# Attention loop on eight cores: products two pairs behind their scores, inserted work behind the product

### What is the reference?

```python
# x: (1, 2048, 128), 16 heads of 8
h = _layernorm(x) * (1 + ca) + sa
v = _log_map_approx(mu, h)                       # row by row
q, k, vv = v @ Wq.T, v @ Wk.T, v @ Wv.T          # split into heads
gh = dynamic_metric(h, mu, W1, b1, W2, b2)       # split into heads
sc = einsum('bhqd,bhkd->bhqk', q * gh, k) / sqrt(8)
out = einsum('bhqk,bhkd->bhqd', softmax(sc), vv) @ Wo.T
x = x + ga * _project_static(_project_static(mu) + out * 0.1)
h = _layernorm(x) * (1 + cb) + sb
x = x + gb * ((silu(h @ wg.T) * (h @ wu.T)) @ wd.T)
```

### Which lines change?

The product of a pair is issued two pairs behind its score (`LAG = 2`), there are six probability buffers in place of four, and an insert is issued behind the product of its iteration instead of ahead of it. At the end of the loop the first placing stands ahead of the last product, as before. Score operands, the three score slots and the waits inside `score`, `product` and `insert` are the same.

```diff
-PROBS = 4
+PROBS = 6
+LAG = 2
@@
-                for pair in range(STEPS // 2 + 1):
+                for pair in range(STEPS // 2 + LAG):
                     if pair < STEPS // 2:
                         score(p, pair)
-                        if p == 0:
-                            insert(pair)
-                    if pair == STEPS // 2:
+                    if pair == STEPS // 2 + LAG - 1:
                         place(p, 0)
-                    if pair:
-                        product(p, pair - 1)
+                    if pair >= LAG:
+                        product(p, pair - LAG)
+                    if pair < STEPS // 2 and p == 0:
+                        insert(pair)
```

### What did one profiled run look like?

The page is one execution under the profiler, slowest core; times in us unless marked ns, Lnnn a source line. Parts: engine busy times, 40 slices in busy tenths (PEclk is TensorE's granted clock), DMA queues, the critical chain, the costliest instruction groups (busy, mean ns, idle before and its releaser), DMA issues.

```text
span 122.2 us, 3636 instructions; the slowest of 8 cores (116.5 to 122.2 us)
## 1 busy us (share of the span) xinstructions
PE 106.1 (87%) x1506; PEld 57.0 (47%) x1508; DVE 70.0 (57%) x290; ACT 74.9 (61%) x94; POOL 21.7 (18%) x22
## 2 busy tenths in 40 slices
PE   5799989894999999999999899999998986859940
PEld 1144636432445555544556444556545444315740
DVE  6287678998267785347776332473912017985630
ACT  4012644614778878898878798878899994003200
POOL 8940470004322003500003500000000000040000
PEclk9999999999599999999999999999999999998699
DMA  4338700113555014200022300025100000000010
GB/s 65 65 92 219 274 0 0 46 40 65 126 127 155 3 38 102 46 3 5 0 48 60 69 5 0 5 43 109 25 5 0 5 0 0 5 0 3 0 32 19
DMA packets 7142, 5.82 MB, mean 48 GB/s; under 512 B 1092, under 2 KB 6484, under 8 KB 7124
## 3 DMA queue, kind: packets, MB, share of 16 engines
q1 hardware_dynamic: 6836, 5.43, 18.6%
q10 hardware_dynamic: 288, 0.14, 0.6%
HBM read 2.73 MB, written 0.13 MB: 23 GB/s over the span
## 4 chain that ended last, share of the span: by engine, by line
PE 49%; ACT 15%; DVE 12%; DMA 7%; SPq 6%; issue 3%; POOL 3%; DVEq 0%
PE ps L524 18%; ACT probs L402 14%; PE ps L540 14%; PE ps L626 4%; DMA cols<-columns_dram 4%; SPq L256 3%; PE ps L421 3%; PE ps L557 3%; SPq L261 2%; PE ps L462 2%; PE ps L456 2%; DMA K_op<-k_parts 2%; DMA Q_op<-shift_bf 1%; POOL pair_root L321 1%; DVE junk L928 1%
## 5 line engine op out<-in xcount | busy, mean ns | idle before, releaser
L402 ACT ACTIVATE probs<-ps 128x1024 f32<-128x1024 f32 x64 | 62.2, 1021 | 13.9 <-PE ps L524 12.9
L540 PE MATMUL ps<-probs,V_op 128*32 128x256 f32 x512 | 35.1, 393 | 0.5 <-ACT probs L402 0.5
L524 PE MATMUL ps<-Q_op,K_op 32*128 32x256 bf16 x768 | 27.4, 274 | 4.0 <-ACT probs L402 2.9
L524 PEld LDWEIGHTS ps<-Q_op,K_op 32*128 32x128 bf16 x768 | 17.8, 94 | 18.8 <-issue 15.0
L421 PE MATMUL ps<-ones_bf 128*128 128x512 bf16 x72 | 20.5, 429 | 3.1 <-DVE ones_bf L663 1.5
L540 PEld LDWEIGHTS ps<-probs,V_op 128*32 128x32 f32 x512 | 13.5, 110 | 13.7 <-issue 4.7
L421 PEld LDWEIGHTS ps<-ones_bf 128*128 128x128 bf16 x74 | 7.6, 108 | 13.0 <-issue 3.8
L321 POOL TENSOR_TENSOR small<-small,half 128x4 f32<-128x4 f32 x4 | 4.0, 1008 | 38.8 <-DVE small L710 38.8
L341 POOL TENSOR_TENSOR tail_small<-tail_small,half 128x2 f32<-128x2 f32 x1 | 0.8, 801 | 37.1 <-DVE tail_small L956 37.1
L321 POOL TENSOR_TENSOR pair_root<-pair_in,half 128x8 f32<-128x8 f32 x4 | 6.5, 1636 | 4.7 <-DVE pair_in L725 4.7
L777 DVE COPY V_op<-ps 128x256 f32<-128x256 f32 (+1 forms) x7 | 3.2, 461 | 4.9 <-PE ps L462 4.9
(11 more groups left out here) (147 smaller groups left out, 110.4 us busy)
## 6 DMA issues: line engine op xcount, KB each, us to landing
K_op<-k_parts SPq DMA_DIRECT2D x24, 64.0 KB, 2.2
x_tm<-x_dram SPq DMA_DIRECT2D x4, 256.0 KB, 5.2
Q_op<-q_parts SPq DMA_DIRECT2D x12, 48.0 KB, 2.0
K_op<-k_parts SPq DMA_DIRECT2D x3, 128.0 KB, 2.6
wmod_sb<-wmod_dram SPq DMA_DIRECT2D x1, 256.0 KB, 5.7
w_att_sb<-w_att_dram SPq DMA_DIRECT2D x1, 192.0 KB, 5.0
wg_f<-wgt_dram SPq DMA_DIRECT2D x1, 192.0 KB, 3.3
wu_f<-wut_dram SPq DMA_DIRECT2D x1, 192.0 KB, 3.3
```

What stands on the lines that cost most here:

```text
L402: act.activation(probs[:, j % PROBS, :], score_slot(j), ACT.Exp).then_inc(S["exped"], 1)
L524: ins = pe.matmul(score_slot(2 * pair + i // 2)[:, i % 2, QT * k:QT * (k + 1)], K_op[rows, b, g, P * (t + k):P * (t + k + 1)], Q_op[rows, ...
L540: ins = pe.matmul(sums(g)[32 * i:32 * (i + 1), :], V_op[:, kt, VW * h:VW * h + 32], probs[:, (2 * pair + i // 2) % PROBS, at:at + QT], sta ...
```

### How fast was the old version?

| | |
|---|---|
| time, median of 3 | 122.14 us (119.93 the lowest) |
| profiled execution, span of the slowest core (core 4) | 122.2 us |
| spans of the eight cores | 116.5 to 122.2 us |
| TensorE matmul busy | 106.1 us (87%) |
| ScalarE busy | 74.9 us (61%) |
| of it the 64 exponentials, L402 | 62.2 us, 1021 ns each |
| VectorE busy | 70.0 us (57%) |
| first and last start of the exponentials | 29.1 and 100.1 us |

### Did it help?

The kernel now needs 11.0% more time.

The changed kernel took 134.39 us (median; 132.73 to 136.02) against 121.66 us for the kernel before in the same session. The ratio is 1.1103, 95% interval 1.0944 to 1.1261: slower by 9.4 to 12.6%. The profiled execution spans 132.5 us.

The account below looks back on a forecast made before the run. ScalarE was taken to bound pairs without an insert, TensorE the 18 with one. From 120 to 122 us, plus 11 to 12 us (about 11 in inserted pairs, 0.5 to 1 at the end), it forecast 132.3 us, range 128.5 to 135.5.

Parts of the forecast that it names:

- The copy is uncovered: Attention loop, 18 pairs with an insert: no product hides VectorE's copy of the insert's bank; about 11 us lost.
- The size per insert: From insert to next score: 0.74 us until the copy, 0.42 copy, 0.1 hand-over; 1.26 us in place of 0.63.
- The deduction of 0.4 us for the first insert of each block: First insert of each of three blocks: it already waits a little, so some 0.4 us comes off the 11.3 us.
- the hand-over: Between the end of VectorE's bank copy and the next score: an estimated 0.1 us per insert.
- The longer lag buys nothing in the loop: Pairs without an insert: ScalarE sets about 2.02 us a pair; scores still need a slot only an exponential frees.
- The end: Loop's end: two products before the placing move it to about 101.0, the last product to 101.5; 0.5 to 1 us lost.
- The way to no loss: Inserted pairs: scores a pair ahead would cover the bank's wait, 2.4 to 2.1 us, near 118 us; three slots forbid it.
- The clock: Whole kernel, risk upward: the new idle gaps could lower the granted clock; no size given.

### Why was the prediction right?

It forecast a loss of about 11 us in the inserted pairs and 0.5 to 1 us at the end, 132.3 us with a range of 128.5 to 135.5; the kernel took 134.39 us, 12.7 us over the 121.66 us of the kernel before. The traces place 11.9 us of it in the inserted pairs and 0.5 us behind the loop. The main cause of the loss is the one it named, and it is shown: **the insert was moved behind the product, so that no TensorE work is left to hide VectorE's copy of the insert's PSUM bank, for which the next score waits.** With the insert moved and the lag left at one pair the kernel took 134.07 us, 10.1% over the kernel before (9.2 to 11.0%); with the lag at two pairs and the insert ahead of the product it took 123.37 us, 1.2% over (0.5 to 2.0%).

- *The copy is uncovered.* In the changed kernel a key insert starts at 45.95, the copy runs from 46.69 to 47.11, and the score starts at 47.26, with 0.61 us of idle TensorE released by the copy. Before, a product ran for 1.0 us between a key insert and the next score, while the copy was made. Doubling the copy tells this apart from an effect of TensorE's order or clock: in the changed kernel it added 5.9 us to the three stages with inserts (141.55 us in all), in the kernel before, with the insert ahead of the product, 0.7 us, and no difference in the time (ratio 0.9957, 0.9875 to 1.0040). With half of the product behind the insert the added time of the stages fell from 11.9 to 4.1 us.
- *The size per insert.* The prediction took 1.26 us from insert to next score in place of 0.63, 0.63 us more, of it an estimated 0.1 us from the copy's end to the score. The traces show 0.15 us there, so 1.31 us and 0.68 us more. All 18 inserts were priced by a key insert. The transposes' inserts are shorter, 0.37 us, but so is their round trip, 1.05 us, and the difference is again 0.68 us; that this comes out was not worked out ahead. The deduction of 0.4 us for the first insert of each block holds: the three first pairs grew by 0.53, 0.58 and 0.58 us, 0.35 us less in sum than three others. Eighteen times 0.68 us less 0.35 us are the 11.9 us of the stages, where the prediction had about 11 us. The one term that was too small is the hand-over.
- *The longer lag buys nothing in the loop.* The prediction said that ScalarE sets the pace where nothing is inserted and that three score slots keep scores from running ahead. It holds: six pairs without an insert took 12.31 us in every variant, 2.05 us a pair where it had 2.02, and the inserted stages took 14.03 and 14.05 us with either lag when the insert stood ahead of the product. Only with the insert behind the product does the lag help, 0.15 us in a stage of six pairs (17.95 against 18.10 us), all of it in the stage's first pair.
- *The end.* It forecast that a second product ahead of the placing moves the placing by 1.0 us, the last product by 0.4 us, and what follows by 0.5 to 1 us. Measured against the end of the last exponential, the placing came 0.81 us later (0.32 us ahead of it where it was 1.13), the last product only 0.07 us later (0.11 us behind it where it was 0.04), and the second projection 0.55 us later (4.51 against 3.96 us). The placing moved less than a product of 1.07 us because two products back to back take 1.93 us, 0.86 us more than one. The shift of the last product was over-sized: before, TensorE had stood idle for 0.54 us between the placing and the last product, and the later placing mostly filled that gap. What counts is VectorE's reciprocal and copies behind the placing. They stand ahead of the second half's eviction in VectorE's order, and that eviction started 1.74 us behind the table load that marks the last exponential's end (114.58 against 112.84) where it had started 1.18 us behind it (102.28 against 101.10).
- *The way to no loss* was that scores run a pair ahead of the exponentials and so cover the wait for the bank; three score slots were said to forbid it. The traces agree: behind each of the 18 inserts the score starts 0.15 us after the copy's end, and the last score, which has no insert ahead of it, waits 0.21 us for an exponential. No run here had more slots, so what they would bring is not shown.
- *The keys of the next block* could also have come late, as the insert that makes them now stands later. They did not in the changed kernel: the last inserted pair of a block, which ends with the first score that reads these keys, took 3.09 us, as the pair ahead of it, and the two pairs behind it took 4.10 us, as before.
- *The clock.* The prediction named a lower granted clock as a risk upward. On seven of the eight cores the stages with inserts ran at full clock, 2.4 GHz, in spite of the gaps. On the slowest, core 7, a stretch at the lower level, 1.2 GHz, began in the first pairs, ahead of any insert, and reached into the first such stage: that stage ran at 0.96 of full clock and took 18.66 us in place of 17.95, and pairs 0 to 2 took 7.57 us in place of 5.98. The kernel before has the like on three cores (0.76 or 0.77 of full clock over pairs 0 to 2, 7.23 to 7.27 us), so the insert's gaps did not bring it. One window over the first inserted stage of core 5, then two of core 7, the first pairs and that stage (busy us of PE, PEld, DVE, ACT, POOL, then the granted clock, DMA share and GB/s):

```profile
35.50:53.40 17.90, 14.64 (x278) 8.26 (x273) 9.17 (x39) 11.88 (x13) 2.64 (x2) 1.00 0.18 42
...
27.20:34.80 7.60, 5.26 (x92) 2.67 (x96) 4.40 (x32) 5.75 (x7) 2.78 (x3) 0.66 0.46 105
34.80:53.40 18.60, 14.98 (x260) 8.23 (x256) 9.07 (x34) 11.79 (x13) 2.30 (x2) 0.96 0.27 64
```

The Trainium skill, PSUM — Partial Sum Buffer, section "PSUM bank collisions raise a hardware error", has the rule that PSUM is to be guarded by bank and quadrant and not by address, since two engines on one of them at once are an error. This kernel keeps to that rule by waiting for the whole copy, and in the trace of the changed kernel each score behind an insert starts only after the copy has ended (0.15 us after). No run here tried the collision itself.

### What carries over to other kernels?

When one engine fills a buffer that another empties and that the first will soon overwrite, the work between the fill and the overwrite is what hides the emptying: here 1.0 us of product behind the insert covered 0.42 us of copy with its hand-overs, and even two copies (0.7 us lost over 18 of them), while the same product ahead of the insert covered nothing and the loss was 0.66 us per insert. Before moving such a step, find who reads its output and who next overwrites it, and compare that round trip (1.31 us here, from the start of the fill) with the work left in it (the fill alone, 0.63 us): the difference, 0.68 us, is what one such step costs. A longer lag of a consumer buys nothing where the producer is held by another buffer (three score slots, 12.31 us in both), and it adds its extra iteration to the drain at the end (0.55 us).

### What did the runs show of the hardware?

Two copies of 128x256 from PSUM on VectorE, neither waiting for the other, start 0.34 us apart although each lasts 0.42 us: 68.74 and 69.08 in one kernel, 64.66 and 65.00 in another. A doubled copy therefore costs 0.34 us and not 0.42 us, which is why the doubling added 0.33 us per insert where it lay on the path, and only 0.01 us in most inserted pairs where a product covered it. The Trainium skill, VectorE: DVE Perf Modes, section "The DRAIN you can't avoid", says that the next operation does not start until the pipeline is empty, and that a next one that is not held starts earlier; these two rows agree with the second half of it.

From the end of VectorE's copy to the start of the score that waits for it, 0.15 us pass (47.11 to 47.26, and 0.15 or 0.16 us in the rows with the copy doubled or half covered).
